# Two additions instead of one between the messages of VectorE, in the equivariant pass of a four-layer graph network

## Time and profile before

| | |
|---|---|
| time, median of 3 runs | 6694.16 us (6693.64 to 6698.91) |
| the profiled execution: its own time, its span | 6696.89 us, 6694.9 us |
| busy over the span | POOL 4681.5 us, DVE 3824.9 us, PE 2854.7 us, ACT 1759.2 us |
| the pass's gathers on POOL, first to last start | 3952.3 to 5115.5 us |
| POOL busy and idle in them | 896.3 us and 280.7 us |
| DVE: additions, x880 | 424.8 us busy, 50.2 us idle before them |

### The profile page before, as it was taken

The page is one execution under the profiler, slowest core; times in us unless marked ns, Lnnn a source line. Parts: engine busy times, 40 slices in busy tenths (PEclk is TensorE's granted clock), DMA queues, the critical chain, the costliest instruction groups (busy, mean ns, idle before and its releaser), DMA issues. The chain is left out here.

```text
span 6694.9 us, 87139 instructions
## 1 busy us (share of the span) xinstructions
PE 2854.7 (43%) x14090; PEld 2150.3 (32%) x14090; DVE 3824.9 (57%) x13954; ACT 1759.2 (26%) x5935; POOL 4681.5 (70%) x4806
## 2 busy tenths in 40 slices
PE   6999999567777660000000046656667200000000
PEld 5788999355545440000000023333335100000000
DVE  4444444665654463666677857777776614434566
ACT  1111001311111010333333357777774000000002
POOL 5777777477777766777777367777774377777763
PEclk7766555787888775555555578888778655555555
DMA  4333333876666622222222053333332322222220
GB/s 112 100 103 100 101 101 97 240 223 197 192 197 193 193 71 56 55 55 55 55 55 53 16 141 103 100 101 101 100 101 58 103 73 56 56 56 56 56 50 20
DMA packets 436177, 660.69 MB, mean 99 GB/s; under 512 B 161589, under 2 KB 273111, under 8 KB 435621
## 3 DMA queue, kind: packets, MB, share of 16 engines
q0 software_dynamic: 184864, 440.99, 26.4%
q10 hardware_dynamic: 127152, 159.92, 7.4%
q1 hardware_dynamic: 123860, 56.46, 3.6%
HBM read 556.31 MB, written 100.68 MB: 98 GB/s over the span
## 5 line engine op out<-in xcount | busy, mean ns | idle before, releaser
L818 POOL DMA_INDIRECT s_rows<-y_split,srcS x880 | 860.5, 978 | 352.4 <-issue 248.6
L1747 POOL DMA_INDIRECT eq_frow<-fx_tab,srcS x880 | 896.3, 1019 | 280.7 <-issue 267.9
L1344 POOL DMA_INDIRECT mb_rows<-x_tab,mb_idx x882 | 832.7, 944 | 343.8 <-issue 259.9
L500 POOL DMA_INDIRECT s_rows<-in_x,srcS x880 | 853.0, 969 | 295.5 <-issue 273.6
L2036 POOL DMA_INDIRECT gt_rows<-h_tab,gt_idx x882 | 834.2, 946 | 290.8 <-issue 265.2
L1769 ACT ACTIVATE eq_pb<-eq_wrow 128x64 f32<-128x64 f32 (+1 forms) x3520 | 864.0, 333 | 333.8 <-DVE eq_msg L1848 281.4
L1793 PE MATMUL eq_ps<-eq_msg,eq_onehot 128*128 128x320 f32 x1760 | 721.3, 569 | 490.7 <-DVE eq_onehot L204 434.1
L1793 PEld LDWEIGHTS eq_ps<-eq_msg,eq_onehot 128*128 128x128 f32 x1760 | 416.9, 248 | 795.0 <-DVE eq_acc L1856 577.7
L1000 DVE TENSOR_TENSOR s_agg<-s_agg,s_ps 128x256 f32 x880 | 369.9, 420 | 444.9 <-PE s_ps L894 315.2
L894 PE MATMUL s_ps<-s_onehot,s_rows 128*128 128x128 bf16 x5280 | 485.8, 249 | 320.0 <-DMA s_rows<-y_split,srcS 277.7
L1453 PE MATMUL mb_ps<-ident,mb_rows 128*128 128x128 f32 x49 | 15.8, 365 | 1384.1 <-ACT mb_rows L1420 1382.7
(11 more groups left out here) (437 smaller groups left out, 6039.6 us busy)
## 6 DMA issues: line engine op xcount, KB each, us to landing
eq_wrow<-w_tab ACTq DMA_DIRECT2D x223, 264.0 KB
w_tab<-s_wrow ACTq DMA_DIRECT2D x220, 264.0 KB
s_es<-in_side ACTq DMA_DIRECT2D x220, 136.0 KB
mb_rows<-x_tab,mb_idx POOLq DMA_INDIRECT x882, 2.6
gt_rows<-h_tab,gt_idx POOLq DMA_INDIRECT x882, 2.6
s_rows<-in_x,srcS POOLq DMA_INDIRECT x880
s_rows<-y_split,srcS POOLq DMA_INDIRECT x880
eq_frow<-fx_tab,srcS POOLq DMA_INDIRECT x880, 2.9
```

The source lines that it names most:

```text
L500: pool.indirect_dma_start(rows[:, n % SLOTS, :], None, a["x"], bass.IndirectOffsetOnAxis(ap=s["srcS"][:, n:n + 1], axis=0)).then_inc(gathe ...
L818: pool.indirect_dma_start(rows[:, n % SLOTS, :], None, t["ys"], bass.IndirectOffsetOnAxis(ap=s["srcS"][:, n:n + 1], axis=0)).then_inc(gath ...
L1344: pool.indirect_dma_start(rows[:, r, n, :], None, t["x1"], bass.IndirectOffsetOnAxis(ap=idx[:, r, n:n + 1], axis=0)).then_inc(gathered[r][ ...
L1747: pool.indirect_dma_start(frow[:, n % SLOTS, :], None, features, bass.IndirectOffsetOnAxis(ap=s["srcS"][:, n:n + 1], axis=0)).then_inc(gat ...
```

```diff
                 tiles = node_tiles(dve, s, q)
-                for u in range(4):
-                    add(q, r, u, tiles[u])
-                    if ahead and u < 3:
-                        message(u, nxt, i + (r + 2) // 4, nr)
+                for part, adds in enumerate(((0, 1), (2, 3), ())):
+                    if ahead:
+                        message(part, nxt, i + (r + 2) // 4, nr)
+                    for u in adds:
+                        add(q, r, u, tiles[u])
                 if ahead:
                     one_hots(nxt, nr)
```

## The result

The changed kernel took 6708.11 us (median of 34 runs), the kernel before 6695.85 us beside it. The ratio is 1.0017, with a 95% interval of 1.0011 to 1.0022: slower by 7 to 15 us.

The account below looks back on a forecast made before the run. GpSimd's gathers were taken to bound the kernel where the change acts. 6694 us plus 1 us at the pass's end, less a few microseconds for a slipping lock, gave 6691 us, range 6628 to 6742 us.

Parts of the forecast that it names:

- GpSimd bounds the pass, and a new order can act only through VectorE becoming slower or through the gathers' length: The pass: 880 GpSimd gathers, 896.3 us busy and 280.7 us between them; VectorE idles until a gather has landed.
- VectorE's turn, with the second message pushed out by 0.85 us, the third by 1.7 us, the one-hots by 1.3 us and half a microsecond of idle time left: VectorE's turn of 5.35 us: an addition directly behind another starts 0.85 us after it, and VectorE still idles before the next.
- The cost comes from VectorE instructions that read two operands from SBUF: Gathers of the pass: their mean is 0.08 us over the undisturbed 0.94 us, about 66 us, taken for such interference.
- A gather is stretched by the message that starts 0.78 us into it: In the turn shown, a gather takes 1.28 us instead of 0.94 us where the third message starts 0.78 us into it.
- the second message starts just where the third did and stretches the same gather equally: VectorE's turn in the new order: the second message, at 4506.1, would stretch the same gather as the third did before.
- The other starts fall beside the sensitive moment: VectorE's turn in the new order: starts other than the second message's would not stretch a gather.
- that cost stays: Gathers of the pass: the interference of about 66 us remains in the new order.
- a lock that slips now and then: GpSimd and VectorE may now and then slip out of their bad phase: less a few microseconds.
- about the same: Whole kernel: a time within 0.2% of the kernel before, chance 0.37.
- the prediction's way to slower: Third message or one-hots hit a second gather each turn, 0.3 us each: +66 us, 6760 us; slower overall had 0.25.
- At the end of the pass the last one-hots come 1.3 us later: End of the pass: the last one-hots come about 1.3 us later, counted as +1 us in the sum.

## Why the prediction was right or wrong

The main cause: in this pass GpSimd issues 880 gathers back to back and nothing else bounds it, so the time follows how long they take. The new order made VectorE's messages and one-hots meet more of their starts: the gathers' busy time went from 896.3 us to 905.6 us, +9.3 us, and the end of the pass, where the last one-hots come later, from 13.3 us to 14.8 us. That is the 12 us measured (10.9 us in the traces). With these VectorE instructions reading one operand from PSUM instead of SBUF, the gathers took 944 ns on average in either order (1019 and 1029 ns otherwise), and the two orders differed by 1.7 us (6626.55 and 6628.26 us).

- **"GpSimd bounds the pass, and a new order can act only through VectorE becoming slower or through the gathers' length": right.** GpSimd's idle time is 280.7 us in both kernels. The two new waits a turn raised the idle time before the additions from 50.2 us to 161.1 us and cost nothing by themselves: with the PSUM operand they were there just the same, and GpSimd's idle time stayed at 282.1 us in both orders. An order with one of the two new waits was the slower one, 6729.89 us, because its stretches were longer (930.9 us of gathers).
- **VectorE's turn, with the second message pushed out by 0.85 us, the third by 1.7 us, the one-hots by 1.3 us and half a microsecond of idle time left: right.** In a turn of the changed kernel the three start 1.85, 3.57 and 4.04 us behind the first message, within 0.03 us of what was worked out, and VectorE idles 0.62 us ahead of the next turn.
- **"The cost comes from VectorE instructions that read two operands from SBUF": right.** It rested on one stretched gather; taking the operand away removed 66 us (6692.94 to 6626.55 us) in the order of before.
- **"A gather is stretched by the message that starts 0.78 us into it": wrong, and the step that failed.** What counts is the instruction that is under way when the gather starts. In the turn that the prediction looked at, both were there: the second message had started 0.09 us before the gather, the third started 0.78 us into it. Over all 880 gathers only the first reading holds: the stretch is what remains of the instruction at the gather's start, less 0.125 us, in each of 224 cases before and 309 after, and a message that starts 0.04 us behind the gather's start does nothing. In the changed kernel 36 gathers had a message or one-hots start 0.70 to 0.86 us into them and none under way at their start; none of the 36 was stretched. So "the second message starts just where the third did and stretches the same gather equally" compared the wrong instructions.
- **"The other starts fall beside the sensitive moment": wrong.** The one-hots met 121 gathers (35.2 us of stretch; 9 and 2.1 us before), the first message 95 (20.5 us; 5 and 1.9 us before). The second message's share fell from 58.5 us to 17.0 us in exchange. A pass in which most of the cost moved to other instructions and its sum came out 9 us apart is not one in which "that cost stays". The few microseconds taken off for a lock that slips now and then rested on no row; the pattern did change, and the stretch grew by 9.3 us.
- **The forecast, 6691 us with a slight gain, missed by 17 us and in its direction**, though the time lay within the range and within the "about the same" that had 0.37. That the sum came within 0.3% was luck: two larger effects nearly cancelled, one that the prediction held for a rival only, and one that it didn't have at all. With the loads of the edge weights left out of the loop, the changed order took 6779.18 us against 6691.13 us in the order of before: without these loads two gathers of each turn are stretched, 144.3 us in all, which was the prediction's way to slower (a second gather of each turn hit, +66 us). What took 69 us of it back is a side effect of the loads. The third message is later in the new order, so ScalarE starts later and issues its load of the weights on top of the turn's fourth gather (0.36 us behind its start in the turn shown). That gather lands later (its last packet ends 2.96 us behind its start instead of 2.20 us, in the median, and from 2.56 to 3.27 us between the 5% and the 95% point; without the loads 2.18 us), which moves VectorE's whole turn against the gathers and breaks up the steady pattern.
- **"At the end of the pass the last one-hots come 1.3 us later": right**; the end behind the last gather grew by 1.5 us in the traces, and by 2.0 us where one operand came from PSUM.

Still open: whether the landing's later median or its spread takes the pattern apart. Having ScalarE issue the load ahead of its scalings was meant to show it, but made ScalarE the engine that sets the pace (5.26 us a turn), so its 6694.87 us say nothing on it. Open too is why, without the loads, the new order settles where two gathers a turn are hit and the old one where one is.

## What to carry to other kernels

Where GpSimd issues gathers back to back and bounds a stage, judge a new order on VectorE by which two-SBUF-operand instructions are under way when gathers start, over many turns and not one: VectorE, which waits for the gathers once a turn and stretches them in its turn, falls into a steady pattern with them, and a small move can turn one hit a turn into two. Then follow what the move shifts on the other engines, down to when a load is issued, because the landing that starts the turn belongs to the pattern. The plain way out is to let such instructions read one operand from PSUM: here that was worth 66 us in the order of before, in a kernel that multiplied by a constant instead of the gathered rows; no run shows it with the right messages. And look at who sets the pace before reading the stretch as a cost: in the run where ScalarE did, at 5.26 us a turn, the 58.4 us of stretch only brought GpSimd to that pace.

## What the runs showed of the hardware

- A gather (an indirect DMA's issue on GpSimd, 0.944 us alone) that starts while VectorE is within an instruction with two SBUF operands takes longer by what remains of that instruction, less 0.125 us (standard deviation 0.006 us, 533 cases in two traces). An instruction that starts behind the gather's start does not stretch it. Nor does one that starts less than 0.035 us ahead of it; from there to about 0.035 us behind the start the instruction itself is longer instead, by up to 0.07 us, and beyond that its duration is the usual one (0.55 us, 0.69 us). With one operand in PSUM there is no effect either way. The Trainium skill, SBUF — State Buffer, section "Who interferes with whom", says that a VectorE instruction with two SBUF inputs contends with a GpSimd instruction that reads SBUF, and that the order of issue decides who blocks; the traces agree (1.28 us against 0.94 us for a gather that starts second), but a gather that starts first held up a `tensor_tensor` by 0.07 us at most. The same section tells of a probe in which `tensor_tensor` did not stall a DMA, and infers that the generation of its descriptors needs only the write interface; for these indirect DMAs the traces say otherwise (the same 1.28 us).
- A transfer of 264 KB from ScalarE's queue, issued near a gather's start, put off its landing by 0.8 us (its last packet ended 2.96 us behind its start against 2.20 us); without the transfer it was 2.18 us. The Trainium skill, DMA: Bandwidth & Descriptors, section "SWDGE vs HWDGE vs iDMA", states that each DMA engine serves the two kinds of queue in turns, which would put the gather's packets between the load's; the traces show only the later landing.
